# A gated cross-attention and FP4 feed-forward layer on one core: packed query and key copies, hidden rows quantised and transposed in two halves, and another order of the first loads

## Chip, cores and metric

The kernel runs on one core of a Trainium2 chip. The metric is the device time of one execution in microseconds: 2212.2 us is the median of three runs (2209.48 to 2212.76).

## What is computed

Per row of x (16 batches of 512 rows, 512 wide), with a context of 120 rows for each batch:

```python
x = x + tanh(g_xattn) * attention(layernorm(x), ctx, fside, mask)   # 16 heads of 32, biases
x = x + tanh(g_ffn) * ffn(layernorm(x))

def ffn(x):                                   # w_gate, w_up: 1408 x 512, w_down: 512 x 1408
    h = silu(fp4_linear(x, w_gate)) * fp4_linear(x, w_up)
    return fp4_linear(h, w_down)

def fp4_linear(x, w):                         # both quantised in blocks of 16 to an 8-value grid
    return einsum('bsk,nk->bsn', fp4(x), fp4(w))
```

In the attention the softmax over the masked logits is multiplied by `fside` after it is normalised. The quantisation divides each block of 16 values by its largest magnitude over 6, rounds to 0, 0.5, 1, 1.5, 2, 3, 4 or 6, and multiplies the scale back.

## The kernel before

**Tiles and steps.** The 8192 rows are 64 tiles of 128 rows, `Tile(b, c)` with batch b and c from 0 to 3. Every engine runs a program written out step by step (`step(T)`, from 4 tiles ahead of the first to one behind the last). In step T the tiles T-1 to T+4 are all at work: gate and up projection of T, down projection of L = T-1, attention output of A = T+1, softmax of N = T+2, queries and scores of Q = T+3, first layer norm of T+4. The order inside a step is one line per engine, at the end of each `step`; engines wait for each other by semaphores only.

**Precision.** Every operand is held as a high and a low float16 part, and a product is three matmuls: high by high, high by low, low by high (`three`). A transposed operand has all its high rows in the first half of the tile and its low rows in the second.

**Queries and keys.** A projection gives `qhi` and `qlo`: four heads (32 partitions each) in each of 4 groups. The score matmuls want the parts of one head stacked in 96 partitions. SP moves them with 12 DMAs per tile (`queries`, L528): for the two high copies and the low one, four DMAs of 32 partitions, each to every fourth of 16 head slots of `qs`. Keys are moved the same way, once for each batch, in the step with c = 1 (`keys`, L542).

**SP's order in a step:** load of x and (c = 2) of the context, keys (c = 1), store of the tile two behind, queries, mask and fside loads (`side`), transposes of the hidden rows (`hidden_t`, L450), of layer-normed rows, of the probabilities twice, and of the quantised rows. SP issues in order: whatever waits holds back all behind it.

**Hidden rows.** `mult` writes silu(gate) times up to `h`; `quantise` scales, rounds and, as its last instruction (`products`, L358), multiplies the grid value with the high and the low part of the block's scale, into the two halves of `hhl`. One DMA transpose takes `hhl` to `hT`, which lies in the bytes of `ha`. The same helper serves the quantised rows of x (`xhl`, `xqT`). TensorE's `down` then does, for each of 11 blocks, the three matmuls of `three`, in 3 pieces with the last scores between the second and third.

**Prologue.** SP and ScalarE load the weights: SP the four attention weights, w_down and w_gate, ScalarE biases, the first context and w_up (`load_gu`, L401). VectorE takes the maxima; GpSimd reduces them across partitions (`all_max`, L571), and makes the low parts of the attention weights (`low`, L582) and the first two row groups of w_down (`down`, L575). VectorE's `rounded` (L968 and on) then quantises w_down and pairs of gate and up rows in the steps ahead of the first tile. In the profile WGU holds w_gate and w_up, WD w_down, and `ha<-hhl` is the transpose of the hidden rows.

Of the kernel before, what the change touches and what calls it, by code (L numbers as in the profile page):

```python
# [34 lines left out]
ALU = mybir.AluOpType  # L35
# [7 lines left out]
P = 128  # L43
# [43 lines left out]
def program(nc, x, ctx, fside, mask, g_xattn, g_ffn, wq, wqb, wk, wkb, wv, wvb, wo, wob,  # L87
# [18 lines left out]
    with ExitStack() as stack:  # L106
# [171 lines left out]
        hq_step, hq_abs, h_part = sem("hq_step"), sem("hq_abs"), sem("h_part")  # L278
        ht_in = sem("ht_in")
        f3_pe, o_ok = sem("f3_pe"), sem("o_ok")  # L280
# [6 lines left out]

        XQ_N, HQ_N = 7, 11
        PARTS = 5
# [7 lines left out]
        def quantise(ve, step, n, T, absolute, parted, src, amax_view, v, a, hilo, sc, sp, nb, run, row):  # L297
# [57 lines left out]
            def products():  # L355
                after()
                ve.wait_ge(parted, T.at(PARTS, PARTS))
                done(nc.vector.tensor_tensor(both, grid3.unsqueeze(1).to_broadcast([P, 2, rows_, run * nb]),  # L358
                                             sp[:, :, :].unsqueeze(2).to_broadcast([P, 2, rows_, run * nb]),
                                             ALU.mult))  # L360
                assert k[0] == n, (k[0], n)
# [42 lines left out]
        def _(sp):  # L404
# [10 lines left out]
            for c in range(NCH):  # L415
                load_gu(sp, 0, w_gate, c)

            def load_x(T):
# [23 lines left out]
            def step(T):  # L442
                A, L, O, Q = T + 1, T + -1, T + -2, T + 3

                def hidden_t():

                    if steps_of(L):
                        sp.wait_ge(hq_step, L.at(HQ_N, HQ_N))
                        hold()
                        sp.dma_start_transpose(hT[:, :, :], hhl[:, :, :].rearrange("p s n -> p (s n)"))\  # L450
                            .then_inc(ht_in, 16)

# [62 lines left out]
                def queries():  # L515
                    if steps_of(Q):
                        sp.wait_ge(q_act, Q.at(5, 5))
                        hold()
                        if (Q + -1).begun():
                            sp.wait_ge(sc_pe, (Q + -1).at(4, 4))  # L520
                        else:
                            sp.wait_ge(wz_step, 4 * KT)
                        for part, src in ((0, qhi), (2, qhi), (1, qlo)):
                            if part == 1:
                                hold()
                                sp.wait_ge(q_low, Q.at(1, 1))
                            for a in range(4):
                                sp.dma_start(qs[32 * part:32 * part + 32, a:H:4, :],  # L528
                                             src[32 * a:32 * a + 32, :, :]).then_inc(qs_in, 16)

                def keys():
                    N = T + 3
                    if T.c == 1 and steps_of(N):
                        sp.wait_ge(k_act, N.b * 5 + 5)
                        hold()
                        sp.wait_ge(k_low, N.b + 1)
                        if (N + -1).begun():
                            hold()
                            sp.wait_ge(sc_pe, (N + -1).at(4, 4))
                        for part, src in enumerate((khi, khi, klo)):  # L540
                            for a in range(4):
                                sp.dma_start(ks[32 * part:32 * part + 32, a:H:4, :],  # L542
                                             src[32 * a:32 * a + 32, :, :]).then_inc(ks_in, 16)
# [16 lines left out]
        def _(po):  # L560
# [24 lines left out]
            all_max(4, 0, 4)  # L585
            low(0)
            all_max(5, 6, 7)
            low(1)
            low(2); low(3)
            po.wait_ge(inv_ok, 1)  # L590
# [113 lines left out]
        def _(ac):  # L704
# [15 lines left out]
            ac.dma_start(cx[0:SK, :], ctx[0]).then_inc(cx_in, 16)  # L720
            for c in range(NCH):
                load_gu(ac, 1, w_up, c)
            ac.wait_ge(small_in, 96)
# [191 lines left out]
        def _(ve):  # L915
# [184 lines left out]
            def step(T):  # L1100
# [108 lines left out]
                def hidden_scales():  # L1209
                    if steps_of(L):  # L1210
                        ve.wait_ge(hm_ok, L.at(NCH, NCH))
                        if (L + -1).begun():
                            ve.wait_ge(ht_in, (L + -1).at(16, 16))
                            ve.wait_ge(hq_step, L.at(HQ_N, 0))
                        h_scales()
# [98 lines left out]
        def _(pe):  # L1314
# [33 lines left out]
            def step(T):  # L1348
# [54 lines left out]
                def scores(u):  # L1403
# [8 lines left out]
                    for i in range(4):  # L1412
                        j = 4 * u + i
                        last = mm(ps_s[u % 2][:, i * SK:(i + 1) * SK], qs[0:96, j, :],
# [3 lines left out]
                def down(gi, m0, m1):  # L1418
# [3 lines left out]
                    if m0 == 0:  # L1422
                        pe.wait_ge(ht_in, L.at(16, 16))
                    if gi == 0 and steps_of(A):
                        pe.wait_ge(x1_ok, A.at(1, 1))
                    elif gi == 0 and (L + -1).begun():
                        pe.wait_ge(o_ok, (L + -1).at(1, 1))
                    for m in range(m0, m1):
                        last = three(ps_d[:, :].rearrange("p (r n) -> p r n", r=KT),
                                     [hT[:, IT * s + m, :] for s in range(2)],  # L1430
                                     [WD[:, :, 2 * m + s, :] for s in range(2)], m == 0, m == IT - 1)
                    if m1 == IT:
                        last.then_inc(f3_pe, 1)

# [98 lines left out]
```

## Time and profile before

| | |
|---|---|
| median of 3 runs | 2212.2 us |
| lowest, highest | 2209.48, 2212.76 us |
| the profiled execution's own time | 2212.98 us |
| its span, first to last instruction | 2211.2 us |
| TensorE, VectorE busy | 1965.7 us (89%), 1983.8 us (90%) |
| GpSimd, ScalarE busy | 1360.5 us (62%), 1268.0 us (57%) |
| mean granted TensorE clock | 0.977 of full speed |
| DMA | 239.75 MB in 768517 packets |

An engine's busy time is a share of the whole span, and the stages differ: the first 220 us are the prologue and the filling of the pipeline. A share says little of what a change is worth; the waits and the timeline of the stretch that it touches do. PE is TensorE, DVE VectorE, ACT ScalarE, POOL GpSimd; SPq is SP's queue of DMA issues. A number in brackets behind an instruction is the idle time of its engine just before it, with what ended it.

### The profile page before, as it was taken

What the parts mean: (1) busy time and instruction counts of PE and PEld (TensorE: products, weight loads), DVE (VectorE), ACT (ScalarE), POOL (GpSimd) and SP (SyncE); (2) the same over time, 40 slices, a digit from 0 to 9 for tenths busy, and PEclk for the clock granted to TensorE, in tenths of its full rate; (3) what the DMA queues carried; (4) which work ended last, traced back from release to release, by engine and by line L of the source; (5) the groups of instructions that cost most, each with busy time, mean ns of one, the idle gap of its engine ahead of it and who ended that gap; (6) DMA issues with size and microseconds to landing.
All of it is one profiled execution on the core that took longest, in us unless ns stands there. A gap on an engine that the chain in (4) does not pass through costs nothing.

```text
span 2211.2 us, 47544 instructions
## 1 busy us (share of the span) xinstructions
PE 1965.7 (89%) x15944; PEld 1107.3 (50%) x15944; DVE 1983.8 (90%) x4924; ACT 1268.0 (57%) x3432; POOL 1360.5 (62%) x1507
## 2 busy tenths in 40 slices
PE   0144899999999999999999999999999999999996
PEld 0143455555555555555555555554555555555542
DVE  4999799999989899899999899899999999999984
ACT  3255666565665566565666556665566556665530
POOL 1425567666666667676666666676666666666641
PEclk9966999999999999999999999999999999999998
DMA  7113466665666565665666565666566655666542
GB/s 245 30 23 57 87 116 122 126 107 112 112 122 120 97 114 117 123 118 106 115 117 117 105 112 112 123 119 111 109 118 117 118 110 108 117 118 119 99 73 46
DMA packets 768517, 239.75 MB, mean 108 GB/s; under 512 B 744336, under 2 KB 744336, under 8 KB 768272
## 3 DMA queue, kind: packets, MB, share of 16 engines
q1 hardware_dynamic: 765001, 233.05, 55.2%
q10 hardware_dynamic: 3271, 3.66, 0.5%
q8 instruction: 126, 2.06, 0.4%
q14 instruction: 119, 0.97, 0.1%
HBM read 41.95 MB, written 16.78 MB: 27 GB/s over the span
## 4 chain that ended last, share of the span: by engine, by line
PE 40%; SPq 23%; DMA 8%; POOL 7%; DVE 6%; issue 4%; ACT 4%; POOLq 0%; DVEq 0%; ACTq 0%
SPq L528 13%; PE ps_f L1319 5%; SPq L542 5%; PE ps_f L1320 5%; PE ps_f L1321 5%; PE ps_d L1319 5%; PE ps_d L1320 5%; PE ps_d L1321 5%; DMA ha<-hhl 4%; POOL se L640 2%; DMA gp<-in_fside_BxSxS 2%; POOL se L636 2%; ACT p L868 2%; DMA xqT<-xhl 1%; PE ps_p L1320 1%
## 5 line engine op out<-in xcount | busy, mean ns | idle before, releaser
L1319 PE MATMUL ps_f<-WGU,xqT 128*128 128x512 f16 (+1 forms) x1536 | 559.5, 364 | 12.0 <-DMA xqT<-xhl 8.0
L1320 PE MATMUL ps_f<-WGU,xqT 128*128 128x512 f16 (+1 forms) x1536 | 558.9, 364 | 0.0
L1321 PE MATMUL ps_f<-WGU,xqT 128*128 128x512 f16 (+1 forms) x1536 | 558.7, 364 | 0.0
L792 ACT ACTIVATE sg<-ps_f,un 128x256 f32<-128x256 f32 (+1 forms) x384 | 168.3, 453 | 561.4 <-PE ps_f L1321 560.7
L824 ACT ACTIVATE se<-se,nmax 128x120 f32<-128x120 f32 x1024 | 388.2, 381 | 0.7
L636 POOL TENSOR_TENSOR se<-se,gp 128x480 f32<-128x480 f32 x256 | 307.9, 1203 | 122.0 <-ACT se L824 122.0
L640 POOL TENSOR_TENSOR se<-se,rden 128x480 f32<-128x480 f32 x256 | 290.3, 1134 | 109.8 <-DVE rden L1179 87.5
L1319 PE MATMUL ps_d<-WD,ha 128*128 128x512 f16 x704 | 267.9, 381 | 24.4 <-DMA ha<-hhl 23.9
L1149 DVE CUSTOM_DVE_ANT_0 se<-ps_s,neg 128x120 f32<-128x120 f32 x1024 | 224.1, 276 | 65.9 <-POOL neg L651 48.1
L1320 PE MATMUL ps_d<-WD,ha 128*128 128x512 f16 x704 | 267.4, 380 | 0.0
L1321 PE MATMUL ps_d<-WD,ha 128*128 128x512 f16 x704 | 267.3, 380 | 0.0
L1319 PEld LDWEIGHTS ps_f<-WGU,xqT 128*128 128x128 f16 x1536 | 150.7, 98 | 162.3 <-DMA xqT<-xhl 9.3
L1321 PEld LDWEIGHTS ps_f<-WGU,xqT 128*128 128x128 f16 x1536 | 151.0, 98 | 156.6 <-issue 4.4
L1320 PEld LDWEIGHTS ps_f<-WGU,xqT 128*128 128x128 f16 x1536 | 151.2, 98 | 142.8 <-issue 3.9
L824 ACT ACTIVATION_READ_ACCUMULATOR se<-se,nmax 128x1 f32 x1024 | 191.8, 187 | 0.0
L1128 DVE SCALAR_TENSOR_TENSOR h<-ps_f,un,sg 128x256 f32<-128x256 f32 (+1 forms) x384 | 169.0, 452 | 15.8 <-ACT sg L792 15.1
L1319 PE MATMUL ps_p<-xT,Wq 128*128 128x128 f16 x1024 | 178.8, 222 | 0.6 <-DMA xT<-xp 0.6
L1320 PE MATMUL ps_p<-xT,Wq 128*128 128x128 f16 x1024 | 178.7, 221 | 0.0
L1321 PE MATMUL ps_p<-xT,Wq 128*128 128x128 f16 x1024 | 178.5, 221 | 0.0
L660 POOL TENSOR_TENSOR xin<-xin,boB 128x512 f32<-128x512 f32 x64 | 83.0, 1297 | 143.6 <-DVE ps_t L1167 143.6
L683 POOL TENSOR_TENSOR qlo<-p,qhi 128x512 f16<-128x512 f32 x64 | 74.5, 1164 | 154.9 <-ACT qhi L871 154.9
L1186 DVE TENSOR_TENSOR ph<-se,ph 128x960 f16<-128x960 f32 x128 | 149.2, 1166 | 2.5 <-ACT ph L803 0.4
(176 smaller groups left out, 4625.7 us busy)
## 6 DMA issues: line engine op xcount, KB each, us to landing
xin<-in_x SPq DMA_DIRECT2D x64, 256.0 KB, 3.0
qs<-qhi SPq DMA_DIRECT2D x512, 32.0 KB, 1.9
out_rows<-x SPq DMA_DIRECT2D x64, 256.0 KB, 2.9
qs<-qlo SPq DMA_DIRECT2D x256, 32.0 KB, 1.9
mraw<-in_mask_BxSxS_ik SPq DMA_DIRECT2D x64, 60.0 KB, 1.9
gp<-in_fside_BxSxS SPq DMA_DIRECT2D x64, 60.0 KB, 1.9
ks<-khi SPq DMA_DIRECT2D x128, 30.0 KB, 1.9
cx<-in_ctx SPq DMA_DIRECT2D x15, 240.0 KB, 3.7
```

The source lines that it names most:

```text
L528: sp.dma_start(qs[32 * part:32 * part + 32, a:H:4, :], src[32 * a:32 * a + 32, :, :]).then_inc(qs_in, 16)
L542: sp.dma_start(ks[32 * part:32 * part + 32, a:H:4, :], src[32 * a:32 * a + 32, :, :]).then_inc(ks_in, 16)
L636: pool.tensor_tensor(e, e, gp[:, r, :].unsqueeze(1).to_broadcast([P, 4, SK]), ALU.mult)\
L640: pool.tensor_tensor(e, e, rden[:, r, 4 * u:4 * u + 4].unsqueeze(2) .to_broadcast([P, 4, SK]), ALU.mult).then_inc(pr_ok, 1)
L792: act.activation(sg[:, c % 2, 0:w], ps_f[c % 2][:, 0:w], ACT.Silu, scale=un[:, 4:5])\
L824: last = act.activation(e, e, ACT.Exp, bias=nmax[:, r, i:i + 1], scale=-1.0, accum_out=den[:, r, i:i + 1])
L1128: vec.scalar_tensor_tensor(dst, ps_f[c % 2][:, w:2 * w].rearrange("p (j b) -> p j b", j=BLOCK // 2), un[:, 5:6], sg[:, c % 2, 0:w].rearran ...
L1149: last = vec.tensor_tensor_reduce(se[:, j * SK:(j + 1) * SK], ps_s[u % 2][:, i * SK:(i + 1) * SK], neg[:, r, :], -1.0, 3.4e38, ALU.add, AL ...
L1186: vec.tensor_tensor(ph[:, u, 1, :, 0:SK], se[:, 8 * u * SK:8 * (u + 1) * SK].rearrange("p (h k) -> p h k", k=SK), ph[:, u, 0, :, 0:SK], AL ...
L1319: mm(out_, a[0], b[0], start=first, stop=False)
L1320: mm(out_, a[0], b[1], start=False, stop=False)
L1321: return mm(out_, a[1], b[0], start=False, stop=last)
```

## The change

It has four parts.

1. **Packed copies.** A query or key copy goes to four neighbouring head slots in place of every fourth, so both sides of the DMA are one run of 512 (480) values for each partition. The score matmuls pick the slot `NG * i + u`, so heads and outputs stay as they were.
2. **Hidden rows in two halves.** The products are two instructions, high part first (`HQ_N` becomes 12). SP transposes the high half when the first is done and the low half after the second, with a semaphore each. `down` runs all 22 matmuls on high rows first, waits for the low half, and runs the 11 on low rows.
3. **w_up on SP.** Its loads are issued by SP, chunk by chunk behind those of w_gate; ScalarE issues none.
4. **GpSimd's first steps.** The second reduction comes ahead of all four `low` steps.

```diff
@@ quantise: products
-                done(nc.vector.tensor_tensor(both, grid3.unsqueeze(1).to_broadcast([P, 2, rows_, run * nb]),
-                                             sp[:, :, :].unsqueeze(2).to_broadcast([P, 2, rows_, run * nb]),
-                                             ALU.mult))
+                if run == 1:
...
+                else:
+                    done(nc.vector.tensor_tensor(both[:, 0, :, :], grid3, over(sp[:, 0, :]), ALU.mult))
+                    after()
+                    done(nc.vector.tensor_tensor(grid3, grid3, over(sp[:, 1, :]), ALU.mult))
@@ SP
             for c in range(NCH):
                 load_gu(sp, 0, w_gate, c)
+                load_gu(sp, 1, w_up, c)
@@ SP: hidden_t
-                        sp.wait_ge(hq_step, L.at(HQ_N, HQ_N))
-                        hold()
-                        sp.dma_start_transpose(hT[:, :, :], hhl[:, :, :].rearrange("p s n -> p (s n)"))\
-                            .then_inc(ht_in, 16)
+                        for s, landed in enumerate((ht_hi, ht_in)):
+                            sp.wait_ge(hq_step, L.at(HQ_N, HQ_N - 1 + s))
+                            hold()
+                            sp.dma_start_transpose(hT[:, IT * s:IT * s + IT, :], hhl[:, s, :]).then_inc(landed, 16)
@@ SP: queries (keys alike)
-                                sp.dma_start(qs[32 * part:32 * part + 32, a:H:4, :],
+                                sp.dma_start(qs[32 * part:32 * part + 32, 4 * a:4 * a + 4, :],
                                              src[32 * a:32 * a + 32, :, :]).then_inc(qs_in, 16)
@@ GpSimd
             all_max(4, 0, 4)
-            low(0)
             all_max(5, 6, 7)
-            low(1)
-            low(2); low(3)
+            low(0); low(1); low(2); low(3)
@@ ScalarE
-            for c in range(NCH):
-                load_gu(ac, 1, w_up, c)
@@ TensorE: scores
-                        j = 4 * u + i
+                        j = NG * i + u
@@ TensorE: down
-                        pe.wait_ge(ht_in, L.at(16, 16))
+                        pe.wait_ge(ht_hi, L.at(16, 16))
...
                     for m in range(m0, m1):
-                        last = three(ps_d[:, :].rearrange("p (r n) -> p r n", r=KT),
-                                     [hT[:, IT * s + m, :] for s in range(2)],
-                                     [WD[:, :, 2 * m + s, :] for s in range(2)], m == 0, m == IT - 1)
+                        for s in range(2):
+                            mm(rows, hT[:, m, :], WD[:, :, 2 * m + s, :], start=m + s == 0, stop=False)
                     if m1 == IT:
+                        pe.wait_ge(ht_in, L.at(16, 16))
+                        for m in range(IT):
+                            last = mm(rows, hT[:, IT + m, :], WD[:, :, 2 * m, :], start=False, stop=m == IT - 1)
                         last.then_inc(f3_pe, 1)
```

SP's queue in a step with c = 1, before (out<-in, then the shape of the DMA):

```order
L422 DMA xin<-in_x 128x512
L542 DMA ks<-khi 32x4x120 x8
L542 DMA ks<-klo 32x4x120 x4
L512 DMA out_rows<-x 128x512
L528 DMA qs<-qhi 32x4x128 x8
L528 DMA qs<-qlo 32x4x128 x4
L432 DMA mraw<-in_mask_BxSxS_ik 128x120
L433 DMA gp<-in_fside_BxSxS_0 128x120
L450 DMA_TRANSPOSE ha<-hhl 128x22x128
L472 DMA_TRANSPOSE xT<-xp 128x8x128
L489 DMA_TRANSPOSE pT<-ph 128x16x128 x2
L461 DMA_TRANSPOSE xqT<-xhl 128x8x128
```

The same step of the changed kernel:

```order
L428 DMA xin<-in_x 128x512
L548 DMA ks<-khi 32x480 x8
L548 DMA ks<-klo 32x480 x4
L518 DMA out_rows<-x 128x512
L534 DMA qs<-qhi 32x512 x8
L534 DMA qs<-qlo 32x512 x4
L438 DMA mraw<-in_mask_BxSxS_ik 128x120
L439 DMA gp<-in_fside_BxSxS_0 128x120
L457 DMA_TRANSPOSE ha<-hhl 128x11x128 x2
L478 DMA_TRANSPOSE xT<-xp 128x8x128
L495 DMA_TRANSPOSE pT<-ph 128x16x128 x2
L467 DMA_TRANSPOSE xqT<-xhl 128x8x128
```

The order is the same; the 24 copies have one run for each partition, and the transpose of 22 blocks is two of 11.

GpSimd in the prologue, before (an ISA row without names stands ahead of each change between reductions and tensor instructions):

```order
L571 ISA wsc<-wmp 128x4
L582 ISA
L582 TENSOR_TENSOR Wq<-xin,Wq 128x4x512
L571 ISA
L571 ISA wsc<-wmp 128x1
L582 ISA
L582 TENSOR_TENSOR Wk<-x,Wk 128x4x512
L582 TENSOR_TENSOR Wv<-se,Wv 128x4x512
L582 TENSOR_TENSOR Wo<-ph,Wo 128x4x512
L575 TENSOR_TENSOR h<-WD,xv 128x704 x4
```

and of the changed kernel:

```order
L577 ISA wsc<-wmp 128x4
L577 ISA wsc<-wmp 128x1
L588 ISA
L588 TENSOR_TENSOR Wq<-xin,Wq 128x4x512
L588 TENSOR_TENSOR Wk<-x,Wk 128x4x512
L588 TENSOR_TENSOR Wv<-se,Wv 128x4x512
L588 TENSOR_TENSOR Wo<-ph,Wo 128x4x512
L581 TENSOR_TENSOR h<-WD,xv 128x704 x4
```

The second reduction moved ahead of the first subtraction, and two of the unnamed rows are gone.

## Rows read from the trace of the kernel before

**Rows 1.** The page, part 4: the chain that ended last, shares of the span.

```profile
PE 40%; SPq 23%; DMA 8%; POOL 7%; DVE 6%; issue 4%; ACT 4%; POOLq 0%; DVEq 0%; ACTq 0%
```

**Rows 2.** Two stretches: busy PE, PEld, DVE, ACT, POOL (instructions); TensorE clock; DMA share, GB/s.

```profile
100.00:200.00 100.00, 43.62 (x472) 38.15 (x472) 92.47 (x168) 57.05 (x125) 29.39 (x23) 0.71 0.18 35
...
300.00:2150.00 1850.00, 1795.93 (x14555) 999.65 (x14554) 1709.94 (x4444) 1118.11 (x3115) 1229.31 (x1383) 1.00 0.60 113
```

**Rows 3.** The waits, 300 to 2150 us: total us, times, longest.

```profile
DVE se L1149 <- POOL neg L651: 44.4, 23, 4.0
...
PE ps_s L1414 <- DMA qs<-qlo: 30.4, 15, 3.3
...
PE ps_d L1319 <- DMA ha<-hhl: 11.3, 12, 2.1
...
PE ps_f L1319 <- DMA xqT<-xhl: 6.2, 11, 1.2
...
PE ps_a L1398 <- DMA pT<-ph: 5.4, 5, 2.9
```

**Rows 4.** Timeline of SP's queue in a step with c = 1: start, us, what.

```profile
993.44 6.38 SPq L542 DMA_DIRECT2D ks<-khi  x8
...
1003.16 5.12 SPq L528 DMA_DIRECT2D qs<-qhi  x8
...
1011.09 0.45 SPq L432 DMA_DIRECT2D mraw<-in_mask_BxSxS_ik  x1
...
1012.13 3.35 SPq L450 DMA_TRANSPOSE ha<-hhl  x1
```

**Rows 5.** Timeline of TensorE in the same step.

```profile
1012.23 0.39 PE L1414 MATMUL ps_s<-ks,qs 96*128 96x120 f16 x4 [2.12 <-DMA qs<-qlo]
...
1018.39 0.39 PE L1319 MATMUL ps_d<-WD,ha 128*128 128x512 f16 x1 [1.45 <-DMA ha<-hhl]
```

**Rows 6.** DMA issues: a query copy's ns (min/median/max), a context load, us to landing.

```profile
L528 SPq DMA_DIRECT2D qs<-qhi x512: 585/601/1819, 127.4 to 2084.8; - x171
...
1026.54 0.37 SPq L502 DMA_DIRECT2D cx<-in_ctx  x1
...
xT<-xp SPq DMA_TRANSPOSE x64, 3.3
...
ha<-hhl SPq DMA_TRANSPOSE x64, 5.3
```

**Rows 7.** Products of VectorE by shape: ns min/median/max.

```profile
L975 DVE TENSOR_TENSOR hhl<-hhl,qs x4: 891/892/893, 84.5 to 108.6; 128x1408 f16<-128x1408 f16 x4
...
L358 DVE TENSOR_TENSOR xhl<-xhl,xsp x64: 672/681/1596, 221.3 to 2154.7; 128x1024 f16<-128x1024 f16 x64
L358 DVE TENSOR_TENSOR hhl<-hhl,hsp x64: 1606/1610/1627, 267.5 to 2191.6; 128x2816 f16<-128x2816 f16 x64
```

**Rows 8.** Prologue: timeline, and all DMA traffic of 10 to 14 and 34 to 38 us.

```profile
32.08 1.62 DVE L933 TENSOR_REDUCE xn<-WD 128x88 f32<-128x1408 f32 x1 [0.69 <-DMA WD<-in_L_ffn_w_down]
...
54.24 0.38 POOL L571 PARTITION_ALL_REDUCE wsc<-wmp  x1 [6.16 <-issue]
...
61.75 4.05 POOL L582 TENSOR_TENSOR Wk<-x,Wk 128x2048 f16<-128x2048 f32 x1 [7.13 <-issue]
...
70.09 3.77 DVE L1029 TENSOR_TENSOR wmp<-wmx 128x2 f32<-128x2 f32 x1
...
73.89 2.12 DVE L1031 TENSOR_SCALAR pT<-pT 128x704 f32<-128x704 f32 x1
...
80.63 2.18 DVE L968 SCALAR_TENSOR_TENSOR h<-ha,h 128x1408 f32<-128x1408 f32 x1
...
DMA packets 1417, 1.43 MB, mean 357 GB/s; under 512 B 722, under 2 KB 722, under 8 KB 1417
...
DMA packets 420, 0.82 MB, mean 204 GB/s; under 512 B 22, under 2 KB 22, under 8 KB 420
```

**Rows 9.** Timeline of TensorE: the last wait for hidden rows.

```profile
2198.61 0.61 PE L1319 MATMUL ps_d<-WD,ha 128*128 128x512 f16 x1 [11.82 <-DMA ha<-hhl]
```

More of the change, by code:

```diff
@@ L278, in program @@
         hq_step, hq_abs, h_part = sem("hq_step"), sem("hq_abs"), sem("h_part")
-        ht_in = sem("ht_in")
+        ht_hi, ht_in = sem("ht_hi"), sem("ht_in")
         f3_pe, o_ok = sem("f3_pe"), sem("o_ok")
@@ L286, in program @@
         held = sem("held")
-        XQ_N, HQ_N = 7, 11
+        XQ_N, HQ_N = 7, 12
         PARTS = 5
@@ L357, in products @@
                 ve.wait_ge(parted, T.at(PARTS, PARTS))
-                done(nc.vector.tensor_tensor(both, grid3.unsqueeze(1).to_broadcast([P, 2, rows_, run * nb]),
-                                             sp[:, :, :].unsqueeze(2).to_broadcast([P, 2, rows_, run * nb]),
-                                             ALU.mult))
+                if run == 1:
+                    done(nc.vector.tensor_tensor(both, grid3.unsqueeze(1).to_broadcast([P, 2, rows_, run * nb]),
+                                                 sp[:, :, :].unsqueeze(2).to_broadcast([P, 2, rows_, run * nb]),
+                                                 ALU.mult))
+                else:
+                    done(nc.vector.tensor_tensor(both[:, 0, :, :], grid3, over(sp[:, 0, :]), ALU.mult))
+                    after()
+                    done(nc.vector.tensor_tensor(grid3, grid3, over(sp[:, 1, :]), ALU.mult))
                 assert k[0] == n, (k[0], n)
@@ L541, in keys @@
                             for a in range(4):
-                                sp.dma_start(ks[32 * part:32 * part + 32, a:H:4, :],
+                                sp.dma_start(ks[32 * part:32 * part + 32, 4 * a:4 * a + 4, :],
                                              src[32 * a:32 * a + 32, :, :]).then_inc(ks_in, 16)
@@ L1212, in hidden_scales @@
                         if (L + -1).begun():
+                            ve.wait_ge(ht_hi, (L + -1).at(16, 16))
                             ve.wait_ge(ht_in, (L + -1).at(16, 16))
@@ L1427, in down @@
                         pe.wait_ge(o_ok, (L + -1).at(1, 1))
+                    rows = ps_d[:, :].rearrange("p (r n) -> p r n", r=KT)
                     for m in range(m0, m1):
-                        last = three(ps_d[:, :].rearrange("p (r n) -> p r n", r=KT),
-                                     [hT[:, IT * s + m, :] for s in range(2)],
-                                     [WD[:, :, 2 * m + s, :] for s in range(2)], m == 0, m == IT - 1)
+                        for s in range(2):
+                            mm(rows, hT[:, m, :], WD[:, :, 2 * m + s, :], start=m + s == 0, stop=False)
                     if m1 == IT:
+                        pe.wait_ge(ht_in, L.at(16, 16))
+                        for m in range(IT):
+                            last = mm(rows, hT[:, IT + m, :], WD[:, :, 2 * m, :], start=False, stop=m == IT - 1)
                         last.then_inc(f3_pe, 1)
```

## The prediction

> **What bounds the kernel now.** The page first. The chain that ended last is 40% TensorE and 23% SP's queue, which only issues DMAs [rows 1]: the queue is late often enough to sit between two pieces of TensorE work. The busy times by stretch tell where. From 300 to 2150 us TensorE is busy 1795.9 of 1850 us at a full granted clock, so this stretch (60 of the 64 tiles) holds 54.1 us of TensorE idleness [rows 2]. From 100 to 200 us it is busy 43.6 us and VectorE 92.5 [rows 2]: the prologue, in which the weights are made ready, is VectorE's. The waits of that stretch name the 54 us: 30.4 for the copies of the low query rows (15 times), 11.3 for the transposed hidden rows (12 times), 6.2 for the transposed quantised rows, 5.4 for the probabilities [rows 3]. In the same stretch VectorE waits 44.4 us for the mask term, which waits for a load that stands behind the query copies on SP [rows 3]. One tile out of four shows all of it at once, the one in which SP copies keys ahead of queries: 12 key copies from 993.44, 12 query copies from 1003.16, the mask load at 1011.09, the hidden transpose at 1012.13 [rows 4]; TensorE stands 2.12 us for the queries and then 1.45 us for the hidden rows [rows 5]. So the stretch is bound by TensorE, held up once in four tiles by SP.
>
> **The change, part by part.**
>
> *Query and key copies.* Each has the same bytes, but 32x512 in place of 32x4x128. One costs SP 0.601 us [rows 6], 0.64 from start to start (8 in 5.12 us [rows 4]). No row has the new shape. Ends: 0.60, if the pieces cost nothing; 0.37, the whole rows of the context load [rows 6]. I take 0.41, near the mask load's 0.45 [rows 4], with 128 rows against 32 here. That is 0.2 us less for each, 2.4 for a dozen. In the crowded tile keys and queries together give back 4.8 us, and 2.12 are needed to remove its wait. Break-even is 2.12 / 24 = 0.09 us for a copy, 0.14 in the worst tile (3.3 us [rows 3]). At my price all 30.4 us go, and the mask load comes some 4.8 us sooner, which clears most of VectorE's 44.4. In other tiles the copies already land before TensorE asks.
>
> *Hidden rows in two halves.* VectorE makes two products of 128x1408 in place of one of 128x2816. The same shape stands in the prologue: 0.891 us, against 1.610 [rows 7]; 2 x 0.891 + 0.04 (the step between two dependent instructions) - 1.61 = 0.21 us more for each tile. The high half is there 0.72 us sooner. On SP the transposes cost 3.35 us for 22 blocks [rows 4], so 1.7 for 11, and the landing median of 5.3 for 22 and 3.3 for 8 [rows 6] gives 3.8 for 11. With SP free sooner as well, the 11.3 us go. The low half lands 1.7 to 2 us behind the high one, and TensorE has 22 matmuls of 512 columns to do first, 4.7 us at its 2.4 GHz: its new wait costs nothing. If that cover were gone (TensorE late by 3 us), nothing changes, as the half would be there too. The fourth group of scores is now issued 1.7 us sooner; its buffer is free by then.
>
> *What VectorE's 0.21 us cost.* VectorE is busy 1709.9 of 1850 us [rows 2], so it has room for 60 x 0.21 = 13 us. But the quantised rows, their transpose and the next gate matmuls form a chain with no slack in about every second tile (the 6.2 us in 11 waits [rows 3]). There the 0.21 us arrive on TensorE: 30 x 0.2 = 6 us lost. Half of the 11.6 us for quantised rows and probabilities came from SP being late, 5.8 us won. Sum of the stretch: 30.4 + 11.3 + 5.8 - 6 = 41.5 us won, of 54.1; bounds 6 (no cheaper copies) and 54.
>
> *Prologue.* It moves in three ways. ScalarE no longer issues the 11 loads of w_up; SP issues them between those of w_gate. These loads ran at 204 GB/s with both queues at work, against 357 earlier, when almost all of it was w_down's on one queue [rows 8]. So I read the limit as the loads' and not the queue's: 5.8 MB of both take 28 us either way. Without w_up beside them the other weights, biases and context, 7.9 MB, are in by about 23 us (22 at 357 GB/s), where the last part of w_down was met at 32.08 [rows 8]. The last of w_gate and w_up still lands at about 52 us. Behind them SP issues the mask, fside and x loads, in by about 57 us and first read near 78. ScalarE, which spent its first 38 us on issuing, scales the attention weights from about 20 to 36 us, ahead of GpSimd's need. GpSimd takes both first reductions together, which removes one reload in each direction: 6.16 and 7.13 us idle with nothing released [rows 8]. The second reduction comes at 25.4, the first subtraction 7.1 us later at 32.5; four of them of 4.05 us end at 48.7, and two down rows of 3.8 us at 56.2. VectorE now comes to the scale section at about 37 us (block maxima of the second chunk, which lands at 34), where GpSimd runs; before, GpSimd was reloading there. Rows show what that means: a product of 128x2 took 3.77 us, to 73.86, where the last of three GpSimd subtractions from 61.75 ends; the 128x704 scaling behind it took 2.12 us, into GpSimd's next instruction [rows 8]. Of the section's fifteen instructions the eight that read two tensors or scale wide ones each lose up to the rest of a GpSimd instruction. I count three stops of some 3.7 us and five of some 0.9: the section ends at 58.5 and not at 43. Then 8.2 us of maxima (waiting for no load, 52 is past), 1.0, 0.4 and 4.6 us of scales: down row 0 starts at 72.7 instead of 80.63 [rows 8], 8 us won, and the rest of the prologue is VectorE's, 90% busy, and moves with it. Bounds: 4, if every stop is a whole instruction; 20, if the two engines don't meet.
>
> The Trainium skill (SBUF — State Buffer, Who interferes with whom) says that a VectorE instruction with two SBUF inputs, or in a two-port mode, and a GpSimd instruction that reads SBUF take a shared pair for the whole instruction, and the later one blocks fully. By that rule this part of the change works against itself, and the 8 us stand; without it they would be 20. The trace agrees, by the 3.77 us.
>
> *Fill.* The first crowded tile, at 250 to 285 us, is ahead of the stretch and has the same wait: 2 us. *Drain.* The last hidden rows: product 0.72 us sooner, landing 5.3 - 3.8 = 1.5 sooner, 2.2 us, straight off TensorE's last wait of 11.82 [rows 9].
>
> Sum: 41.5 + 8 + 2 + 2.2 = 53.7 us. The profiled execution took 2213.0 us (span 2211.2), so 2159.3; the median of the runs is 0.8 us under it: **2158.5 us**.
>
> **The rivals.** A difference of 0.2%, 4.4 us, is about what can be told here from no change.
>
> *A, as above* (2158.5; own range 2145 to 2172).
>
> *B, the prologue gives its whole 20 us.* VectorE keeps its turn between short instructions and GpSimd waits instead. For it: in the steady stretch few of VectorE's products stretch, with GpSimd busy 1229.3 of 1850 us [rows 2]. Against it: the two long ones of [rows 8], back to back. 12 us more: 2146, less with a fuller gain in the stretch, 2135.
>
> *C, the change doesn't do what it says: a copy costs SP the same.* Then in the crowded tiles only the hidden wait goes: 11.3 - 6 in the stretch, 8, 2.2 and nothing else, 15.5 us: 2196.7. For it: a load of 4x512 for each partition and one of 512 both take about 0.5 us of SP, so pieces may be free. Against it: both that are cut into 256 or 240 bytes cost 0.60, all whole rows less.
>
> The Trainium skill (DMA: Bandwidth & Descriptors, Anatomy of one DMA) counts descriptor generation as small, many descriptors being emitted before their cost shows. By that rule C holds. No row here has one piece count against another at equal bytes; the 0.37 to 0.60 of [rows 6] lean the other way.
>
> *D, slower: the split products meet GpSimd.* Place: the two hidden products in each tile. The quantised product has the price: 0.681 us alone, 1.596 when GpSimd was in [rows 7], 0.92 more. If both halves met a GpSimd instruction each time, VectorE would need 0.21 + 1.83 = 2.04 us more per tile. Of its 140 us idle in the stretch [rows 2] the listed waits make 96 (44.4 the largest), 1.6 us per tile; what passes that lengthens the tile. The 12.2 us won in prologue, fill and drain are 0.2 per tile, so the point is 1.8 us. At 2.04: 60 x 0.44 - 12.2 = 14 us slower, 2226. Against it: none of the 64 hidden products took over 1.627 us [rows 7]; GpSimd has nothing ready there, since its next instruction waits for VectorE's.
>
> **How the numbers follow.** A 0.62, B 0.19, C 0.13, D 0.03, 0.03 for no change from effects that cancel. The low end is B with most of the stretch's 54 us: 2132. The high end takes in A with a price of 0.52, where some query waits stay, 2180, and part of C: 2186. Left out are most of C, D and the rest, under 0.2. Faster 0.94, same 0.03, slower 0.03.
>
> **What the profile after would show.** SP's query and key copies at about 0.41 us each; no TensorE wait for query copies or hidden rows from 300 us on, and a tile of 28.8 to 29 us where 31 to 33 stood; waits for the quantised rows 5 to 12 us in sum; two products of 0.89 us; the stretch of 60 tiles at 1808 us. Ahead of it: GpSimd's two reductions by 26 us, its first subtraction at 32 to 33, VectorE's scale instructions of up to 4 us between 37 and 58, down row 0 at 70 to 75 us. Wrong would be: copies still at 0.60 (C), the scale section without long instructions (B), hidden products over 1 us (D), w_gate and w_up landing past 60 us on one queue.

## The result, and the profile after

The changed kernel took 2188.1 us (median; 2185.0 to 2192.9) against 2212.2: a ratio of 0.9897, 95% interval 0.9865 to 0.9928. That is 24 us faster; 53.7 us were forecast (2158.5, range 2132 to 2186), so less than half of the forecast gain came, and the time lies just above the range. The profiled execution took 2192.9 us, with a span of 2191.1, 20.1 under the 2211.2 of before.

The chain that ended last (answers to [rows 1]) has lost little of SP, and VectorE has grown:

```profile
PE 29%; SPq 20%; DVE 18%; POOL 9%; issue 7%; DMA 6%; ACT 3%; POOLq 0%; DVEq 0%; ACTq 0%
```

The long stretch (answers to [rows 2]; it ends at 2130, as the last tiles now come 20 us sooner):

```profile
300.00:2130.00 1830.00, 1787.98 (x14513) 995.92 (x14511) 1709.43 (x4481) 1117.61 (x3110) 1243.93 (x1378) 1.00 0.59 114
```

TensorE still idles 42.0 us in it. The waits of VectorE and of TensorE in it (answers to [rows 3]):

```profile
DVE se L1151 <- POOL neg L655: 27.2, 14, 2.7
```

```profile
PE ps_s L1417 <- DMA qs<-qlo: 21.9, 14, 2.5
PE ps_f L1322 <- DMA xqT<-xhl: 12.0, 22, 1.9
PE ps_a L1401 <- DMA pT<-ph: 6.4, 6, 2.2
PE ps_d L1434 <- DMA ha<-hhl: 1.2, 2, 0.9
```

The waits for hidden rows fell from 11.3 us to 1.2, those for the queries only from 30.4 to 21.9, and those for the quantised rows doubled. SP's queue in a crowded tile, the one with both key and query copies (answers to [rows 4]):

```profile
980.66 6.18 SPq L548 DMA_DIRECT2D ks<-khi  x8
986.88 2.49 SPq L548 DMA_DIRECT2D ks<-klo  x4
...
990.12 4.94 SPq L534 DMA_DIRECT2D qs<-qhi  x8
995.17 2.44 SPq L534 DMA_DIRECT2D qs<-qlo  x4
997.79 0.44 SPq L438 DMA_DIRECT2D mraw<-in_mask_BxSxS_ik  x1
...
998.82 3.14 SPq L457 DMA_TRANSPOSE ha<-hhl  x2
```

and TensorE at the end of those copies (answers to [rows 5]):

```profile
998.89 0.38 PE L1417 MATMUL ps_s<-ks,qs 96*128 96x120 f16 x4 [1.56 <-DMA qs<-qlo]
```

Eight query copies took 5.12 us [rows 4] and take 4.94. By themselves (a line's instructions, ns min/median/max; answers to [rows 6] and [rows 7]):

```profile
L534 SPq DMA_DIRECT2D qs<-qhi x464: 507/590/1607, 316.2 to 2065.5; - x155
```

```profile
L363 DVE TENSOR_TENSOR hhl<-hhl,hsp x64: 874/880/893, 261.1 to 2173.6; 128x1408 f16<-128x1408 f16 x64
```

```profile
L365 DVE TENSOR_TENSOR hhl<-hhl,hsp x64: 891/892/894, 262.1 to 2174.5; 128x1408 f16<-128x1408 f16 x64
```

**Where the 20.1 us came from.** Cut at the first matmul of each tile's query projection, read from TensorE's timeline. "First" is the first of them; "57 tiles" runs from the sixth to the 63rd projection, by the tile's place c in its group of four. In c = 1 SP copies keys and queries (the crowded tile); in c = 0 and c = 2 TensorE also projects keys and values.

```
kernel (us)              first   c=1 x14  c=2 x15  c=3 x14  c=0 x14  57 tiles  span
before                   117.5    447.2    468.0    406.8    437.4    1759.3   2211.2
after                    112.4    426.6    471.4    403.3    447.0    1748.3   2191.1
e1 copies alone          116.1    434.8    467.2    404.9    439.5    1746.4   2197.2
e2 halves alone          117.2    434.7    470.9    403.4    445.3    1754.3   2201.1
e3 prologue alone        113.8    445.1    466.9    405.9    437.8    1755.8   2203.9
e4 reductions alone      119.4    446.6    467.7    407.1    439.6    1761.0   2215.2
e5 loads alone           103.7    444.2    467.2    405.1    439.9    1756.3   2193.2
e6 after, one product    112.8    419.5    479.5    403.4    437.4    1739.7   2181.5
e7 after, keys by ACT    114.1    398.4    470.4    403.3    443.6    1715.8   2156.7
e9 e7, old reductions    105.6    398.6    471.0    403.3    442.4    1715.3   2149.8
e10 e9, one product      103.6    397.7    471.5    403.3    437.3    1709.8   2141.6
e11 before, keys by ACT  116.6    408.5    467.6    405.7    437.2    1719.0   2167.7
```

Before to after: 5.1 us up to the first projection, 3.0 from there to the sixth, 11.0 in the 57 tiles and 1.0 behind them. One profiled execution is not exact to a microsecond here: the first projection comes at 116.1 to 117.5 us in the four kernels of the table with the old prologue and at 112.4 to 114.1 in the four with the new one, so its 5.1 us are 3.6 in the mean. The 57 tiles are a gain of 20.6 in the crowded ones and 3.5 in c = 3, and a loss of 9.6 in c = 0 and 3.4 in c = 2.

In the prologue (timelines of GpSimd and of VectorE; answers to [rows 8]):

```profile
21.50 0.39 POOL L577 PARTITION_ALL_REDUCE wsc<-wmp  x1 [19.75 <-DVE wmp L984]
29.27 0.50 POOL L577 PARTITION_ALL_REDUCE wsc<-wmp  x1 [7.37 <-DVE wmp L996]
36.76 4.06 POOL L588 TENSOR_TENSOR Wq<-xin,Wq 128x2048 f16<-128x2048 f32 x1 [6.99 <-issue]
40.79 4.14 POOL L588 TENSOR_TENSOR Wk<-x,Wk 128x2048 f16<-128x2048 f32 x1
44.90 4.15 POOL L588 TENSOR_TENSOR Wv<-se,Wv 128x2048 f16<-128x2048 f32 x1
49.01 4.33 POOL L588 TENSOR_TENSOR Wo<-ph,Wo 128x2048 f16<-128x2048 f32 x1
53.31 8.73 POOL L581 TENSOR_TENSOR h<-WD,xv 128x704 f32<-128x704 f32 x4
```

```profile
23.69 4.92 DVE L935 TENSOR_REDUCE xn<-WD 128x88 f32<-128x1408 f32 x3
28.64 0.52 DVE L996 TENSOR_REDUCE wmp<-xn 128x1 f32<-128x352 f32 x1
```

```profile
36.99 2.29 DVE L935 TENSOR_REDUCE pT<-WGU 128x128 f32<-128x2048 f32 x1 [2.48 <-DMA WGU<-in_L_ffn_w_up]
...
39.88 1.14 DVE L1008 TENSOR_SCALAR sg<-xn,wfa 128x352 f32<-128x352 f32 x1
41.06 4.08 DVE L954 TENSOR_SCALAR hsc<-sg 128x352 f32<-128x352 f32 x1
45.17 4.26 DVE L955 TENSOR_TENSOR pT<-hsc,sg 128x352 f32<-128x352 f32 x1
49.46 4.63 DVE L962 TENSOR_TENSOR qs<-hsc,pT 128x704 f16<-128x704 f32 x1
54.13 2.42 DVE L963 TENSOR_TENSOR qs<-sg,qs 128x704 f16<-128x704 f32 x1
...
77.02 1.62 DVE L970 SCALAR_TENSOR_TENSOR h<-ha,h 128x1408 f32<-128x1408 f32 x1
```

VectorE's three instructions of over 4 us end at 45.14, 49.43 and 54.09, 0.2 to 0.8 us behind the ends of GpSimd's subtractions at 44.93, 49.05 and 53.34. And the last wait for hidden rows (answers to [rows 9]), 2.24 us shorter:

```profile
2178.36 6.94 PE L1434 MATMUL ps_d<-WD,ha 128*128 128x512 f16 x22 [9.58 <-DMA ha<-hhl]
```

### The profile page after: what moved, and what is told of

It is laid out like the page before. It is cut to its first block, busy times and chain, and to the rows that moved or that the text cites. A ratio compares the mean times of both kernels' runs of the same rounds, so it can differ in the third digit from the quotient of the medians.

```text
span 2191.1 us, 47733 instructions
## 1 busy us (share of the span) xinstructions
PE 1966.0 (90%) x15944; PEld 1106.2 (50%) x15944; DVE 2002.3 (91%) x4988; ACT 1270.4 (58%) x3432; POOL 1383.5 (63%) x1507
## 4 chain that ended last, share of the span: by engine, by line
PE 29%; SPq 20%; DVE 18%; POOL 9%; issue 7%; DMA 6%; ACT 3%; POOLq 0%; DVEq 0%; ACTq 0%
SPq L534 9%; SPq L548 5%; PE ps_d L1434 5%; PE ps_f L1322 5%; PE ps_f L1323 4%; PE ps_f L1324 4%; POOL se L644 3%; DMA xqT<-xhl 3%; PE ps_d L1438 2%; POOL se L640 2%; SPq L495 2%; DVE se L1151 2%; DMA gp<-in_fside_BxSxS 2%; POOL neg L655 2%; DVE ph L1188 1%
## 5 line engine op out<-in xcount | busy, mean ns | idle before, releaser
L1434 PE MATMUL ps_d<-WD,ha 128*128 128x512 f16 x1408 | 326.4, 381 | 10.8 <-DMA ha<-hhl 10.8
L1434 PEld LDWEIGHTS ps_d<-WD,ha 128*128 128x128 f16 x1408 | 132.2, 98 | 150.7 <-DMA ha<-hhl 11.6
L826 ACT ACTIVATION_READ_ACCUMULATOR se<-se,nmax 128x1 f32 x1024 | 197.0, 192 | 0.0
L1438 PE MATMUL ps_d<-WD,ha 128*128 128x512 f16 x704 | 162.4, 379 | 0.0
```

The source lines that it names most:

```text
L826: last = act.activation(e, e, ACT.Exp, bias=nmax[:, r, i:i + 1], scale=-1.0, accum_out=den[:, r, i:i + 1])
L1434: mm(rows, hT[:, m, :], WD[:, :, 2 * m + s, :], start=m + s == 0, stop=False)
L1438: last = mm(rows, hT[:, IT + m, :], WD[:, :, 2 * m, :], start=False, stop=m == IT - 1)
```

## The experiments

**One part of the change at a time.** e1 is the kernel before with the packed slots alone (queries shown; the keys' line is changed alike):

```
-sp.dma_start(qs[32 * part:32 * part + 32, a:H:4, :],
+sp.dma_start(qs[32 * part:32 * part + 32, 4 * a:4 * a + 4, :],
...
-j = 4 * u + i
+j = NG * i + u
```

> The kernel before with the packed query and key copies alone. Theory 1 (the number of pieces hardly enters what SP pays for a copy; after the change a copy still took 0.590 us against 0.601): copies at 0.59, some 0.3 us less in each crowded tile, the waits for query copies fall from 30.4 to about 25 us, and the run is 2 to 6 us faster, 2206 to 2210. Theory 2 (the price counts, and in the full change something else ate it): copies under 0.5 us and a run over 15 us faster. Theory 3 (fewer packets also let the transposes beside them pass sooner): copies at 0.59, but the transposes of probabilities and quantised rows over 0.1 us shorter, and 8 to 12 us faster.

Measured: 2197.9 us against 2209.4, ratio 0.994 (0.9927 to 0.9954): 11.5 us faster by the medians, 13 by the ratio. That is over twice theory 1's 2 to 6 us and near theory 3's upper edge of 12. TensorE's waits in 300 to 2130 us:

```profile
PE ps_s L1414 <- DMA qs<-qlo: 17.2, 14, 2.0
PE ps_d L1319 <- DMA ha<-hhl: 14.7, 16, 2.0
```

The copies stay at 0.590 us, so theory 2 is out, and the transposes' medians hardly move (probabilities 1.95 to 1.94 us, quantised rows 1.55 to 1.56), which leaves theory 3 without its mechanism. What a copy gives back is small: twelve of them in a row span 7.51 us in the median where they spanned 7.77, 0.022 each. From the first key copy to the end of the last query copy a crowded tile takes 16.65 us in the mean of twelve such tiles, against 17.38: 0.53 of the 0.73 us are the 24 copies. TensorE stands at the end of exactly these copies, and each crowded tile is 0.89 us shorter (447.2 - 434.8 over 14), 12.4 of the 12.9 us in the 57 tiles; what the 0.16 beyond the 0.73 are is not shown. Theory 1 has the right mechanism and too small a size.

e2 is the kernel before with the two products, the two transposes and the down projection by halves.

> The kernel before with the hidden rows in two halves alone (two products, two transposes, the down projection with all high rows first). Theory 1: the 11.3 us of waits for hidden rows go to about 1, the waits for the transposed quantised rows rise from 6.2 to about 12 us, the query waits stay near 30, the drain gives 1 to 2 us: 4 to 8 us faster, 2204 to 2208. Rival: VectorE's 0.2 us more for each tile arrive on TensorE in every tile, 12 us, and it comes out level or up to 4 us slower; or nothing of them arrives and it is 12 us faster.

Measured: 2201.6 us, ratio 0.996 (0.9944 to 0.9975). The hidden waits fall from 11.3 to 0.7 us and those for quantised rows rise to 11.5. By the table the crowded tiles give 12.6 us, c = 0 and c = 2 take back 10.8. That is theory 1, with a gain of 7.8 us by the medians and 8.8 by the ratio at the edge of its 4 to 8.

e3 is both edits of the prologue, e4 GpSimd's order alone, e5 the loads of w_up on SP alone. The order (e3 and e4):

```
 all_max(4, 0, 4)
-low(0)
 all_max(5, 6, 7)
-low(1)
-low(2); low(3)
+low(0); low(1); low(2); low(3)
```

The loads (e3 and e5):

```
 for c in range(NCH):
     load_gu(sp, 0, w_gate, c)
+    load_gu(sp, 1, w_up, c)
...
-for c in range(NCH):
-    load_gu(ac, 1, w_up, c)
```

> The kernel before with the two edits of the prologue alone (w_up's loads on SP between w_gate's, both first reductions ahead of GpSimd's subtractions). Theory 1 (the steady stretch is untouched): VectorE's first down row begins at 77.0 us as after the full change, the first tile 5.1 us sooner, and the run is 4 to 5.5 us faster, 2207 to 2208. Rival (what the prologue gives is passed on in full only with the other parts): the first tile is under 3 us sooner.

> The kernel before with the order of GpSimd's reductions alone; w_up's loads stay on ScalarE. Theory 1 (the scale section gets slow because GpSimd subtracts while VectorE runs it, and ScalarE's scaling of the attention weights still comes late, at 38 us): the subtractions start at 42 to 44 us, the scale section has its long instructions all the same, and the run is within 3 us of the kernel before. Rival (the reload that is spared is all that counts): 5 us faster, as both edits together.

> The kernel before with the loads of w_up on SP alone; GpSimd's order stays as it was (reduction, subtraction, reduction, three subtractions). The order alone made the call 5 to 6 us longer, both together 6 us shorter. Theory 1 (the loads are what helps: w_down is in by 29 us in place of 32 and ScalarE scales the attention weights from 24 us): the first subtraction starts at about 30 us, the second reduction at 40, and the call is 5 to 15 us shorter than that of the kernel before, 2195 to 2204. Rival (the two edits need each other, since the second reduction now stands behind the first subtraction and holds up VectorE's scales): no shorter than before, 2207 to 2213.

Measured: e3 2203.5 (ratio 0.9972, 0.9962 to 0.9982); e4 2215.6 (1.0022, 1.0013 to 1.0031), slower than the kernel before; e5 2195.0 against 2213.0 (0.993, 0.9906 to 0.9955). One edit alone gives over twice what both do, and the other is a loss. e5 is its theory 1, at the fast end of the range. e3 has down row 0 at 77.6 us, near the full change's 77.0. e4's time fell outside both of its expectations; its subtractions begin at 43.86 us and the scale section is as long as in the full change (23.5 us against 22.4), so the mechanism of theory 1 holds and its size was short. GpSimd and VectorE in e5:

```profile
29.27 4.06 POOL L583 TENSOR_TENSOR Wq<-xin,Wq 128x2048 f16<-128x2048 f32 x1 [7.14 <-issue]
39.45 0.38 POOL L572 PARTITION_ALL_REDUCE wsc<-wmp  x1 [6.12 <-issue]
47.50 4.05 POOL L583 TENSOR_TENSOR Wk<-x,Wk 128x2048 f16<-128x2048 f32 x1 [7.68 <-issue]
```

```profile
42.25 0.53 DVE L952 TENSOR_TENSOR pT<-hsc,sg 128x352 f32<-128x352 f32 x1
...
56.22 3.54 DVE L932 TENSOR_REDUCE pT<-WGU 128x128 f32<-128x2048 f32 x2 [4.70 <-DMA WGU<-in_L_ffn_w_up]
...
68.19 1.62 DVE L967 SCALAR_TENSOR_TENSOR h<-ha,h 128x1408 f32<-128x1408 f32 x1
```

The scale section runs from 41.43 to 46.88 us, while GpSimd is in a reload (its idle time between a reduction and the next subtraction, in which it waits for nothing that the profile shows): 5.5 us where the change has 22.4. The product of 128x352 takes 0.53 us here and 4.26 beside a subtraction. One reload more (7.68 us) costs GpSimd less than the meeting costs VectorE: down row 0 begins at 68.2 and not 77.0, although VectorE now waits 4.70 us for the last part of w_up. The Trainium skill (SBUF — State Buffer, Who interferes with whom) has the later of the two engines block for the whole instruction; the trace agrees, with 4.26 against 0.53 us for one product.

**What VectorE's second product costs.** e6 is the changed kernel with one product again; both transposes stay and both wait for it.

```
-XQ_N, HQ_N = 7, 12
+XQ_N, HQ_N = 7, 11
...
-if run == 1:
-    done(nc.vector.tensor_tensor(both, grid3.unsqueeze(1).to_broadcast([P, 2, rows_, run * nb]),
...
-    done(nc.vector.tensor_tensor(both[:, 0, :, :], grid3, over(sp[:, 0, :]), ALU.mult))
-    after()
-    done(nc.vector.tensor_tensor(grid3, grid3, over(sp[:, 1, :]), ALU.mult))
+done(nc.vector.tensor_tensor(both, grid3.unsqueeze(1).to_broadcast([P, 2, rows_, run * nb]),
```

> The changed kernel with VectorE's hidden product made in one instruction again; both transposes and the order of the down projection stay. Theory 1 (VectorE's 0.21 us per tile reach TensorE, and twice in one tile of four, since VectorE last waits for TensorE two tiles earlier): the tiles that read 31.4 us go back to 30.9, the waits for the quantised rows from 12 to 6 us, half-clock stretches after them vanish; the waits for the hidden rows rise to 2 to 5 us; 6 to 10 us faster than the changed kernel, 2178 to 2183. Rival (the extra time in those tiles comes from the split transposes on SP, not from VectorE): the 31.4 us tiles stay and the call is level with the changed kernel, 2185 to 2190.

Measured: 2183.6 us, ratio 0.9871 (0.9854 to 0.9887), 4.4 under the changed kernel's median (the two ratios' intervals overlap). c = 0 is back at 437.4, to the tenth what it was before, from 447.0, and the crowded tiles gain another 7.1; but c = 2 loses 8.1, of which 5.1 in two tiles of 34.7 and 33.7 us, in each of which TensorE waits some 2 us for quantised rows. e10 below has the same product and not these tiles (471.5); what made them was not found. The waits for quantised rows fall to 10.7 and not to 6. So in c = 0 the product's time does reach TensorE, and the split transposes cost nothing there. In c = 2 this isn't so: every kernel of the table with the split transposes has 470.4 us or more, with one product or two, and every one without has 468.0 or less. What of the split costs those 3 us was not tried.

**What a copy costs SP.** e8 is the changed kernel; of its query copies four stay whole, four move 16 pieces of 32 bytes for each partition (every other piece left out), four only 256 bytes in one piece (the rest of the low rows left out).

> The changed kernel, in which from the second tile on four of the twelve query copies move 16 pieces of 32 bytes for each partition (512 in all; every other piece of the rows is left out) and four move 256 bytes in one piece (the rest of the low rows is left out), while four stay whole at 1024 bytes in one piece. Theory 1 (SP pays for the instruction, not for pieces or bytes): all three shapes at 0.57 to 0.60 us. Rival (pieces count once there are many): the 16 pieces above 0.7 us and the 256 bytes at 0.5 or less.

```profile
L541 SPq DMA_DIRECT2D qs<-qhi x464: 512/624/1728, 318.4 to 2066.7; - x155
L541 SPq DMA_DIRECT2D qs<-qlo x232: 507/590/1712, 323.7 to 2069.3; - x116
```

The low rows: 256 bytes in one piece cost the same 0.590 us as 1024. The high rows hold two shapes: eight in a row take 5.16 us in the median where eight whole ones take 4.96, 0.05 more for each with 16 pieces. With 0.011 more for 4 pieces (0.601 [rows 6] against 0.590) that is under 4 ns a piece both times. Theory 1 missed only its upper edge. The Trainium skill (DMA: Bandwidth & Descriptors, Anatomy of one DMA) counts descriptor generation as small, for DMAs that GpSimd issues; the runs agree for SP's, with 0.05 us for 15 pieces more.

**Taking copies off SP.** In a crowded tile ScalarE idles ahead of its silus (its timeline in the changed kernel):

```profile
994.78 0.47 ACT L794 ACTIVATE sg<-ps_f,un 128x256 f32<-128x256 f32 x1 [4.37 <-PE ps_f L1324]
```

e7 is the changed kernel with the four low key copies on ScalarE's queue:

```
-for part, src in enumerate((khi, khi, klo)):
+for part, src in enumerate((khi, khi)):
...
-hidden_magnitude(); weights(1); silu(0); weights(2)
+hidden_magnitude(); weights(1); silu(0); keys_copy(); weights(2)
...
+def keys_copy():
+    if T.c == 1 and steps_of(N):
+        ac.wait_ge(k_low, N.b + 1)
...
+            ac.wait_ge(sc_pe, (N + -1).at(4, 4))
+        for a in range(4):
+            ac.dma_start(ks[64:96, 4 * a:4 * a + 4, :], klo[32 * a:32 * a + 32, :, :]).then_inc(ks_in, 16)
```

> The changed kernel with the four copies of the low key rows issued by ScalarE behind its first silu of the tile, where it idles 4.4 us. Theory 1 (the tile in which keys are copied is held up by SP's issue time alone, 0.59 us for a copy): SP's queries come 2.4 us sooner, the 21.9 us of query waits go to under 3, the 27 us of VectorE's waits for the mask term fall below 10, and the call is 10 to 14 us faster than the changed kernel, 2174 to 2178. Rival (the copies' own landing or the DMA engines' load sets the wait): the waits stay above 12 us, and it is under 5 us faster.

Measured: 2158.8 us, ratio 0.9756 (0.9739 to 0.9773), 29 us under the changed kernel, where 10 to 14 were expected. TensorE's waits, and the copies on ScalarE:

```profile
PE ps_f L1332 <- DMA xqT<-xhl: 10.8, 21, 1.4
PE ps_a L1411 <- DMA pT<-ph: 5.0, 7, 2.2
...
PE ps_s L1427 <- DMA qs<-qlo: 0.7, 1, 0.7
```

```profile
L883 ACTq DMA_DIRECT2D ks<-klo x64: 514/622/1516, 116.4 to 1943.1; - x64
```

and in one crowded tile, ScalarE's queue and ScalarE itself:

```profile
976.60 1.43 ACTq L883 DMA_DIRECT2D ks<-klo  x2
977.80 1.28 ACT L794 ACT_TABLE_LOAD   x1
978.07 1.29 ACTq L883 DMA_DIRECT2D ks<-klo  x2
...
984.31 0.47 ACT L794 ACTIVATE sg<-ps_f,un 128x256 f32<-128x256 f32 x1 [4.38 <-PE ps_f L1334]
```

The copies are issued beside ScalarE's own instructions and leave its idle time as it was, 4.38 us for 4.37.

VectorE's waits for the mask term fall from 27.2 to 0.4 us, and thirteen of fourteen crowded tiles take 28.4 us. In these TensorE is busy from end to end, as in this one (columns as in [rows 2]), so 28.4 is the tile's floor:

```profile
1570.70:1599.10 28.40, 28.40 (x230) 15.62 (x229) 26.94 (x65) 17.33 (x48) 19.60 (x23) 1.00 0.59 114
```

The expectation had summed the listed waits and had no floor for this tile; against 28.4 the crowded tiles of the changed kernel stood 29 us too long and those of before 49.6.

e11 is the kernel before with that one edit, e9 is e7 with GpSimd's old order, e10 is e9 with one product.

> The kernel before with nothing changed but the four copies of the low key rows, which ScalarE issues. Theory 1 (the crowded tile, in which SP copies keys and queries, is all of the query and hidden waits; it stood at 32.3 us and runs at 28.4 where SP comes 2.4 us sooner in the changed kernel): crowded tiles at 28.4 to 29.5 us, query waits from 30.4 to under 8, hidden waits from 11.3 to under 4, and the call is 35 to 48 us shorter than the kernel before, 2165 to 2178, more than the whole change gave. Rival (the copies' pieces and the hidden halves are needed as well): under 25 us shorter.

> The changed kernel with the low key copies on ScalarE and GpSimd's first subtraction back between its two reductions, as before the change; the loads of w_up stay on SP. Theory 1 (with both reductions first, GpSimd's subtractions fall together with VectorE's scale section and cost 9 us; with one between, the section runs while GpSimd reloads): the scale section takes 5 to 6 us in place of 23, down row 0 begins at 68 us in place of 77, and the call is 8 to 10 us shorter than the changed kernel with the low key copies on ScalarE, 2149 to 2151. Rival (what the prologue gives is lost again on the way to the steady stretch): under 4 us shorter, 2155 to 2159.

> As the kernel with the low key copies on ScalarE and the first subtraction back in its place, with VectorE's hidden product in one instruction again and both transposes behind it. Theory 1 (two products cost TensorE 0.45 us in every tile in which the quantised rows bind): those tiles at 30.9 us in place of 31.4, the crowded tile stays at 28.4 us, and it is 4 to 8 us shorter than with two products, 2142 to 2146. Rival (with the crowded tile relieved, the later high half is missed there instead): level with two products, within 2 us.

Measured, against 2210.5: e11 2167.8 (0.9806, 0.9784 to 0.9828); e9 2151.3 (0.973, 0.9706 to 0.9755); e10 2143.4 (0.9698, 0.9677 to 0.972). Moving four copies is worth 43 us by itself, almost twice the change under study, though e11 keeps some of its hidden waits (8.5 us, where under 4 were expected). e9 came 7.5 us under e7 by the medians, 5.8 by the ratios, and not 8 to 10; its down row 0 begins at 70.4. e10 came 7.9 us under e9, at the upper edge of its 4 to 8: 5.1 in c = 0, which is at 437.3, and 2.0 ahead of the first projection, where the two kernels are the same: that part is luck. e10 beats both kernels, by 3.0 and 2.0%.

## Why the prediction missed

The sign was right, and the sum of its likeliest case over twice too large. For the stretch of 60 tiles it had 41.5 us; TensorE's idle time there fell by 12.1, from 54.1 to 42.0. Of the 29.4 that are missing, the query waits are 21.9.

*The price of a copy* is the step that failed: "I take 0.41". It is 0.590, next to the end of 0.60 that the text named. The 0.37 to 0.45 of [rows 6] and the mask load were read as the price of whole rows; e8 shows that bytes (256 or 1024) don't matter and pieces barely do. So those rows differ from the copies in something else, and what makes a context load cost 0.37 us was not tried. With it went "all 30.4 us": 8.5 went. Rival C, which the text held for less likely, had the price. Its time of 2196.7 is too slow all the same, as it credited the query waits with nothing: TensorE stands at the end of 24 copies, so the 0.5 to 0.7 us that these did save arrive in every crowded tile (e1: 11.5 to 13 us).

*Break-even at 2.12 us* was read off a listed wait. The tile was 3.5 us over its floor of 28.4 in the mean (e7), since VectorE's waits for the mask and the hidden waits stood in it too. At 0.41 for a copy the 4.8 us would have covered that as well, so this error alone would not have spoiled the forecast.

*The hidden halves:* the products at 0.88 and 0.89, the transposes' landing at 3.8, the hidden waits down to 1.2 and the drain's wait down by 2.24 are as forecast. The stretch behind the last counted tile gained only 1.0 of that (in e2 3.1).

*VectorE's 0.21 us* (0.20 measured: 1.807 us for both products against 1.610) were priced at 6 us lost. Without the second product the 57 tiles are 8.7 us shorter in e6 (1748.3 to 1739.7) and 5.5 in e10 (against e9), so this price was near. In c = 0 the median went from 30.9 to 31.4 us, and e6 and e10 show that it is the product. How 0.20 us on VectorE become 0.47 in a tile is open; one part is shown below. What no term had is the 3.4 us lost in c = 2, which stay without the second product. The *5.8 us won* where SP comes sooner never came: the waits for quantised rows went from 6.2 to 12.0, those for probabilities from 5.4 to 6.4. e11, in which SP has four copies less and nothing else is changed, has 6.0 and 4.4, so an earlier SP wins little there. What ends these waits was not settled.

*The prologue* gained 5.1 us in this pair of traces, 3.6 in the mean, and not 8. The blocking by GpSimd was priced well: the scale section was forecast at 21.5 us (37 to 58.5) and took 22.4, from 39.9 to 62.3. It began late because a part of w_up, for which VectorE waited until 36.99, was to land at 34. GpSimd's instructions, which it then met, were 4.3 us late too (36.76 for 32.5), because the second reduction came at 29.27 and not at 25.4. The w_down loads were in, but VectorE had the four block maxima of w_down still to do, 1.6 us each without a wait, and the term had only the loads' time.

"52 is past" was wrong as well: the last part of w_up landed at 58.1, which cost nothing here, as the section ended later still. And the 357 GB/s of 10 to 14 us were not w_down's: the second and third attention weights landed at 12.3 and 15.3 us, w_down's first part at 23.4. The other rate held, with 203 GB/s at 34 to 38 us with all loads on SP. What the prologue's term did not have is the other order: with the first subtraction between the reductions the section falls into a reload. The saved reload was booked as the gain, and by e5 and e9 it is a loss of 6 to 9 us inside the change (0.9972 against 0.993; 0.9756 against 0.973).

*The fill* gave 3.0 for 2.

## What to carry over

Price a queue's instruction by its kind and not by its bytes, and when one queue is the bound, count instructions and look for another engine whose queue can issue some: four of 24 copies moved to ScalarE's queue gave 43 us, cheaper copies 11.5 to 13. Take the floor of a repeated piece of work from its undisturbed repeats or from another kernel, and measure the loss against it, since the listed waits hide part of one another. VectorE instructions that GpSimd's hold up belong where GpSimd is idle for a reason of its own; removing that reason can cost more than it gives.

## What the runs showed of the hardware

A wait of TensorE can cost its length again. In one c = 0 tile of the changed kernel TensorE waited 1.87 us for quantised rows; the windows before, during and after what followed (columns as in [rows 2]; the clock stands third from the end):

```profile
705.80:707.80 2.00, 0.13 (x9) 0.04 (x2) 1.93 (x3) 1.90 (x6) 0.85 (x1) 1.00 0.49 148
707.80:711.20 3.40, 3.40 (x9) 1.28 (x10) 3.15 (x9) 3.34 (x4) 2.35 (x4) 0.52 0.27 90
711.20:717.00 5.80, 5.80 (x28) 2.55 (x26) 3.23 (x4) 0.95 (x2) 2.89 (x4) 0.99 0.23 54
```

The granted clock is at its lower level, 1.2 GHz, for 3.4 us behind the idle 2 us, and seven matmuls are 0.63 us long in place of 0.38. From the first matmul after the wait to the first at the old pace it is 3.64 us for nine, where nine take 1.92 at 0.21 apart: 1.7 us more. The tile took 34.5 us where its neighbours of the same kind take 31.4. It isn't so each time: in the tile of 33.7 us of e6 TensorE waits 1.9 us, and the granted clock of the whole tile is 1.00. Over the stretch it decides little: 28 matmuls of over 0.6 us before, 34 after, about a microsecond.

ScalarE's queue takes 0.622 us for a copy for which SP's takes 0.590.
